# Attention passes: the two halves of the exponentials added on GpSimd, and remainder and bias made in place

## Chip, core and metric

One core of a Trainium2 chip runs the whole kernel. The metric is the device time of one execution in microseconds. The kernel before takes 25358.17 us, the median of 3 runs (25355.9 to 25366.09).

## What is computed

The kernel is a chain of layers on an image of 128 channels and 224 x 224 points. The change touches the first of them, attention within each row of the image and, separately, within each column, with 8 heads of 16 channels:

```
qkv = conv1x1(x, qkv_w, qkv_b).reshape(b, 3, HEADS, HD, h, w)
scores = einsum('bhdiw,bhdix->bhiwx', q, k) * SCALE + bias
attn = softmax(scores, axis=-1)
out = einsum('bhiwx,bhdix->bhdiw', attn, v).reshape(b, c, h, w)
```

The columns' pass has the same form with the other axis and other weights. Both results pass on to a depthwise convolution, two Mamba scans, a global attention, an MLP and a third Mamba scan, none of which is changed.

## The kernel before

Each layer is a phase of its own, with all engines joined at its end. `attention_phase` is called twice, for rows (tiles named `ah_`) and for columns (`av_`). It works on pairs of lines, 112 pairs in a pass. TensorE, ScalarE and VectorE each run `iteration(m, q)` for m from -3 to 112: the first and last few are written out, and the ones between are a loop whose body holds four iterations. In an iteration there are 16 slots; the table `ATTN_SLOTS` sets at which slot a step stands, the same for every pair. Iteration m does the following for several pairs at once:

- TensorE makes the transposed scores of pair m (`scores_t`, L1340, one head of one line in each slot, in two matmuls for the two halves of the keys) and ScalarE takes their exponentials into `pt` (`exponential`, L1158), which holds for each of 16 units two halves of 112 keys by 224 queries.
- TensorE makes the plain scores of pair m+1 (`scores`, L1354, two units in a slot during the first eight), VectorE their maxima (`maximum`, L1257), splits them in three bf16 parts (`split_maxima`), TensorE transposes those (L1403), VectorE copies them out (`spread_maxima`, L1275), and SyncE sends them by DMA into the stacked operand (`lift`, L1048). The transposed scores of the next pair wait for that DMA (`lifted`).
- `products` (L1369) makes numerators (`NUM`, weights `va`, the values) and denominators (`DEN`, weights `ones`) of a line in four quarters of eight matmuls, those of line 0 of pair m at slots 9 to 12, those of line 1 at slots 0 to 3 of the next iteration. A quarter sums over both halves of the keys. An f32 matmul shows as two records in the profile. The last one raises `pv_done`.
- VectorE takes the reciprocal of the denominators (`normalize`, L1296) and multiplies (L1299) into `on`; ScalarE adds the bias from there into `obuf` (`finished`, L1190).
- Queries and keys of pair m+3 go to `full`, and are split in three bf16 parts: ScalarE the first (`first_parts`, L1172), VectorE the remainder into `rest` (`rests`, L1286), ScalarE the second (`second_parts`, L1176), VectorE the third (`third_parts`, L1290). SyncE stacks them by twelve DMAs a pair.

GpSimd has only copies: `take_q` (L1102) and `take_v` (L1106) bring input lines to TensorE's operands, `put` (L1110) brings a finished pair back into the block of 28 lines. A block is 14 pairs; its code is a loop of two pairs, run four times, and six pairs written out. Every engine runs its own list in order, and waits at semaphores.

## Time and profile before

| | |
|---|---|
| median of 3 runs | 25358.17 us |
| the profiled execution | 25358.77 us, its span 25357.1 us |
| TensorE, VectorE, GpSimd busy over the span | 82%, 89%, 72% |
| horizontal pass | from 0 to about 2557 us |
| vertical pass | from there to about 5093 us |

The profile is of one execution. Busy time of TensorE is that of its matmuls; a matmul's weight load is a record of its own. An idle time in square brackets stands ahead of an instruction, with what ended it.

### The profile page before, as it was taken

The numbers are of one execution on the slowest core, as the hardware profiler recorded it, in microseconds if no ns is written. First come the engines' busy times: TensorE is split into PE (matmuls) and PEld (weight loads), VectorE is DVE, ScalarE is ACT, GpSimd is POOL, SyncE is SP. The second block draws the span as 40 slices with busy tenths as digits, with TensorE's granted clock in tenths as the row PEclk, the third lists the DMA queues.
The fourth block names the chain that finished last, engine by engine and source line by source line (L and its number), as shares of the span: only waits on it lengthen the run. The fifth ranks groups of instructions, "written<-read, shape, count | busy, mean of one in ns | idle before, by whom it ended". The sixth has DMA issues, their size and how long they took to land. (4 is left out here: it accounts for less than half of the span.)

```text
span 25357.1 us, 442842 instructions
## 1 busy us (share of the span) xinstructions
PE 20833.7 (82%) x104302; PEld 7898.7 (31%) x104302; DVE 22546.6 (89%) x27363; ACT 15649.8 (62%) x24791; POOL 18242.7 (72%) x15394
## 2 busy tenths in 40 slices
PE   7888788888888888887888888888778888888887
PEld 4444444443222222222222222222432222222222
DVE  7777777788999999998999999999868888888988
ACT  4555455514666666666666666666766666666666
POOL 0000111115999999998999999999758888888888
PEclk9999999999999999998888888888889999999999
DMA  5555788742111111111111111111341111111111
GB/s 84 85 85 78 84 84 84 78 101 68 35 36 36 36 36 36 35 37 35 39 39 39 39 39 39 39 39 38 99 132 32 32 31 32 32 31 31 32 32 30
DMA packets 1444871, 1299.49 MB, mean 51 GB/s; under 512 B 638384, under 2 KB 1060528, under 8 KB 1443312
## 3 DMA queue, kind: packets, MB, share of 16 engines
q1 hardware_dynamic: 1436384, 1259.61, 25.5%
q0 software_dynamic: 7056, 25.69, 0.2%
q14 instruction: 1130, 9.26, 0.1%
q8 instruction: 301, 4.93, 0.1%
HBM read 303.02 MB, written 206.05 MB: 20 GB/s over the span
## 5 line engine op out<-in xcount | busy, mean ns | idle before, releaser
L442 POOL TENSOR_TENSOR chunked_hc<-chunked_hs,chunked_cc 128x512 f32<-128x512 f32 x3136 | 3945.2, 1279 | 721.5 <-PE chunked_psY L812 368.4
L442 POOL TENSOR_TENSOR backward_hc<-backward_hs,backward_cc 128x512 f32<-128x512 f32 x3136 | 3939.7, 1273 | 279.7 <-DVE backward_hs L661 251.2
L442 POOL TENSOR_TENSOR forward_hc<-forward_hs,forward_cc 128x512 f32<-128x512 f32 x3136 | 3923.0, 1270 | 174.1 <-DVE forward_hs L664 148.3
L664 DVE TENSOR_TENSOR_SCAN chunked_hs<-chunked_da,chunked_hs,chunked_psX 128x512 f32<-128x512 f32 x3136 | 3974.4, 1270 | 0.0
L661 DVE TENSOR_TENSOR_SCAN backward_hs<-backward_da,backward_hs,backward_psX 128x512 f32<-128x512 f32 x3136 | 3971.7, 1269 | 0.0
L664 DVE TENSOR_TENSOR_SCAN forward_hs<-forward_da,forward_hs,forward_psX 128x512 f32<-128x512 f32 x3136 | 3968.9, 1268 | 0.0
L561 ACT ACTIVATE backward_da<-backward_psD,backward_decay 128x512 f32<-128x512 f32 x3136 | 2078.0, 684 | 1143.1 <-PE backward_psD L791 1064.9
L649 DVE TENSOR_TENSOR chunked_psX<-chunked_bb,chunked_psX 128x512 f32<-128x512 f32 x3136 | 2119.0, 678 | 735.5 <-PE chunked_psX L799 694.1
L561 ACT ACTIVATE forward_da<-forward_psD,forward_decay 128x512 f32<-128x512 f32 x3136 | 2071.3, 684 | 1012.2 <-PE forward_psD L791 966.5
L561 ACT ACTIVATE chunked_da<-chunked_psD,chunked_decay 128x512 f32<-128x512 f32 x3136 | 2066.2, 683 | 943.1 <-PE chunked_psD L791 914.1
L649 DVE TENSOR_TENSOR backward_psX<-backward_bb,backward_psX 128x512 f32<-128x512 f32 x3136 | 2109.0, 675 | 187.4 <-PE backward_psX L799 173.5
L649 DVE TENSOR_TENSOR forward_psX<-forward_bb,forward_psX 128x512 f32<-128x512 f32 x3136 | 2105.3, 674 | 185.6 <-PE forward_psX L799 147.8
L799 PE MATMUL forward_psX<-forward_stack,forward_lanes 96*128 96x512 bf16 x4704 | 1704.1, 419 | 356.9 <-DVE forward_hs L664 350.0
L799 PE MATMUL backward_psX<-backward_stack,backward_lanes 96*128 96x512 bf16 x4704 | 1722.2, 423 | 307.3 <-DVE backward_hs L661 301.3
L791 PE MATMUL backward_psD<-backward_stack,backward_lanes 96*128 96x512 bf16 x3136 | 1332.9, 425 | 696.9 <-ACT backward_da L561 480.9
L791 PE MATMUL forward_psD<-forward_stack,forward_lanes 96*128 96x512 bf16 x3136 | 1319.2, 421 | 667.8 <-ACT forward_da L561 426.2
L791 PE MATMUL chunked_psD<-chunked_stack,chunked_lanes 96*128 96x512 bf16 x3136 | 1248.5, 398 | 752.1 <-ACT chunked_da L561 338.4
L799 PE MATMUL chunked_psX<-chunked_stack,chunked_lanes 96*128 96x512 bf16 x4312 | 1488.2, 393 | 348.0 <-DVE chunked_hs L664 347.7
L1110 POOL COPY ah_xb<-ah_obuf 128x448 f32 (+1 forms) x112 | 66.2, 591 | 2286.3 <-ACT ah_obuf L1190 2286.3
L1158 ACT ACTIVATE ah_pt<-ah_psT 112x448 f32<-112x448 f32 x1792 | 941.3, 540 | 1071.6 <-PE ah_psT L1340 1058.7
L1158 ACT ACTIVATE av_pt<-av_psT 112x448 f32<-112x448 f32 x1792 | 941.5, 541 | 1037.1 <-PE av_psT L1340 1024.1
L1110 POOL COPY av_xb<-av_obuf 128x448 f32 (+1 forms) x112 | 121.1, 1081 | 2014.9 <-ACT av_obuf L1190 2014.9
(342 smaller groups left out, 44672.7 us busy)
## 6 DMA issues: line engine op xcount, KB each, us to landing
ah_st<-ah_parts SPq DMA_DIRECT2D x1344, 112.0 KB, 4.4
av_st<-av_parts SPq DMA_DIRECT2D x1344, 112.0 KB, 4.7
forward_stack<-forward_parts SPq DMA_DIRECT2D x2352, 64.0 KB, 2.0
backward_stack<-backward_parts SPq DMA_DIRECT2D x2352, 64.0 KB, 2.0
chunked_stack<-chunked_parts SPq DMA_DIRECT2D x2352, 64.0 KB, 2.0
le_hin<-h_att SPq DMA_DIRECT2D x28, 1120.0 KB, 5.8
le_vin<-v_att SPq DMA_DIRECT2D x28, 1120.0 KB, 5.8
forward_xin<-x SPq DMA_DIRECT2D x98, 257.0 KB, 2.8
```

The lines of the kernel that those rows point to most:

```text
L442: eng.tensor_tensor(hc[:, u % SUMS, :], hs[:, u, :], cc[p][:, :], ALU.mult).then_inc(c_done, 1)
L561: eng.activation(da[:, v % DECAYS, :], psD[bank(f"rep{v}", m, p)][:, :], ACT.Exp, scale=decay[:, v:v + 1]).then_inc(drained, 1)
L649: eng.tensor_tensor(psX[u % XREPS][:, :], bb[p][:, :], psX[u % XREPS][:, :], ALU.mult).then_inc(product_done, 1)
L661: eng.tensor_tensor_scan(hs[:, u, ::-1], da[:, u % DECAYS, ::-1], source[:, ::-1], hs[:, u, 0:1], ALU.mult, ALU.add).then_inc(scan_done, 1)
L664: eng.tensor_tensor_scan(hs[:, u, :], da[:, u % DECAYS, :], source[:, :], hs[:, u, T - 1:T], ALU.mult, ALU.add).then_inc(scan_done, 1)
L791: eng.matmul(psD[bank(f"rep{v}", m, p)][:, :], lanes[:, s, :], stack[:, b, r, 0, :], start=True, stop=True).then_inc(filled, 1)
L799: mm = eng.matmul(psX[u % XREPS][:, :], lanes[:, s, :], stack[:, b, r, 1, :], start=True, stop=True)
L1110: eng.tensor_copy(lines(tile, r), two(obuf[p])).then_inc(line_out, 1)
L1158: eng.activation(pt[:, u, :, :], psT[u % 2][0:HALF, :, :], ACT.Exp).then_inc(p_ready, 1)
```

## The change

The two halves of the exponentials of a unit are added on GpSimd (`add_halves`) into `both`, a ring of 11 tiles, and the denominators take the sum: one matmul for each unit instead of two. The remainder overwrites `full` instead of `rest`, the normalized output goes to `obuf` directly and gets its bias there, and some setup tiles share memory with others. Waits are moved accordingly.

```diff
-        tb1 = sb("tb1", [C, SIDE], BF16)
-        tb2 = sb("tb2", [C, SIDE], BF16)
-        tf = [sb(f"tf{i}", [C, SIDE]) for i in (0, 1)]
-        rest = sb("rest", [C, 2, W2])
-        on = sb("on", [C, W2])
+        both = sb("both", [C, 11, SIDE])
+        tf = [both[:, i, :] for i in (0, 1)]
+        tb1, tb2 = parts[0][:, 0, 0, 0:SIDE], parts[0][:, 0, 1, 0:SIDE]
+        both_ready = sem("both_ready")
...
+            def add_halves(n, l):
+                for u in range(8 * l, 8 * l + 8):
+                    need(eng, p_ready, 16 * n + u + 1)
+                    if u == 0:
+                        need(eng, pv_done, 2 * n)
+                    if u == 11:
+                        need(eng, pv_done, 2 * n + 1)
+                    eng.tensor_tensor(both[0:HALF, u % 11, :], pt[:, u, 0, :], pt[:, u, 1, :], ALU.add).then_inc(both_ready, 1)
...
                     for j in (0, 1):
                         par = (n0 + j) % 2
+                        add_halves(n0 + 2 * k + j + 1, 0)
                         take_q(n0 + 2 * k + j + QA, (par + QA) % 2, buf, 4 * k + 2 * j + 2 * QA)
                         take_v(n0 + 2 * k + j + VA, (par + VA) % 2, buf, 4 * k + 2 * j + 2 * VA)
+                        add_halves(n0 + 2 * k + j + 1, 1)
                         put(n0 + 2 * k + j, par, buf, 4 * k + 2 * j)
...
             def queries(n):
                 need(eng, q_filled, n + 1)
-
-                need(eng, rest_ready, n)
+                need(eng, part3_ready, n)
...
-                eng.activation(parts[p][:, 1, :, :], rest[:, :, :], ACT.Copy).then_inc(part2_ready, 1)
+                eng.activation(parts[p][:, 1, :, :], full[:, :, :], ACT.Copy).then_inc(part2_ready, 1)
...
             def finished(n, p):
                 need(eng, norm_done, 2 * n + 2)
-                need(eng, line_out, n - 1)
-                eng.activation(obuf[p][:, :], on[:, :], ACT.Identity, bias=W["bv"]).then_inc(obuf_ready, 1)
+                eng.activation(obuf[p][:, :], obuf[p][:, :], ACT.Identity, bias=W["bv"]).then_inc(obuf_ready, 1)
...
             def keys(n):
                 need(eng, k_filled, n + 1)
-                need(eng, rest_ready, n)
-                need(eng, part1_ready, n)
+                need(eng, part2_ready, n)
+                need(eng, part3_ready, n)
...
-                eng.tensor_tensor(rest[:, :, :], full[:, :, :], parts[p][:, 0, :, :], ALU.subtract).then_inc(rest_ready, 1)
+                eng.tensor_tensor(full[:, :, :], full[:, :, :], parts[p][:, 0, :, :], ALU.subtract).then_inc(rest_ready, 1)
...
-                eng.tensor_tensor(parts[p][:, 2, :, :], rest[:, :, :], parts[p][:, 1, :, :],
+                eng.tensor_tensor(parts[p][:, 2, :, :], full[:, :, :], parts[p][:, 1, :, :],
...
-                need(eng, obuf_ready, n)
-                eng.tensor_tensor(on[:, SIDE * l:SIDE * l + SIDE], rec[:, :], psO[l][:, NUM, :],
+                need(eng, line_out, n - 1)
+                eng.tensor_tensor(obuf[p][:, SIDE * l:SIDE * l + SIDE], rec[:, :], psO[l][:, NUM, :],
                                   ALU.mult).then_inc(norm_done, 1)
...
-                for a in (0, 1):
+                if what == NUM:
+                    for a in (0, 1):
+                        for j in range(4):
+                            eng.matmul(psO[l][32 * j:32 * j + 32, NUM, :], va[p][:, 2 * l + a, j, s, :],
+                                       pt[:, 8 * l + 2 * j + s, a, :], start=(s == 0 and a == 0),
+                                       stop=(s == 1 and a == 1))
+                else:
+                    if s == 0:
+                        need(eng, both_ready, 16 * n + 8 * l + 8)
                     for j in range(4):
-                        lhsT = va[p][:, 2 * l + a, j, s, :] if what == NUM else ones[:, s, :]
-                        mm = eng.matmul(psO[l][32 * j:32 * j + 32, what, :], lhsT, pt[:, 8 * l + 2 * j + s, a, :],
-                                        start=(s == 0 and a == 0), stop=(s == 1 and a == 1))
+                        mm = eng.matmul(psO[l][32 * j:32 * j + 32, DEN, :], ones[:, s, :],
+                                        both[0:HALF, (8 * l + 2 * j + s) % 11, :], start=(s == 0), stop=(s == 1))
```

The six pairs of a block that are written out get the two calls of `add_halves` in the same places, and so does the first pair, ahead of the first block.

On GpSimd, two pairs of those written out, at the end of the first block, stood like this before (`xq`, `xv` are the operands of the projections, `xb` the block):

```order
L1102 COPY ah_xq<-ah_xb 128x448 [waits ah_k_filled]
L1106 COPY ah_xv<-ah_xb 128x448 [waits ah_v_filled]
L1110 COPY ah_xb<-ah_obuf 128x448 [waits ah_obuf_ready]
L1102 COPY ah_xq<-ah_xb 128x448 [waits ah_k_filled,ah_blk_loaded1]
L1106 COPY ah_xv<-ah_xb 128x448 [waits ah_v_filled]
L1110 COPY ah_xb<-ah_obuf 128x448 [waits ah_obuf_ready]
```

The same place with the change, the first of these pairs (`both` is the ring of sums, `pt` the exponentials):

```order
L1121 TENSOR_TENSOR ah_both<-ah_pt 112x224 [waits ah_pv_done,ah_p_ready]
L1121 TENSOR_TENSOR ah_both<-ah_pt 112x224 [waits ah_p_ready] x7
L1102 COPY ah_xq<-ah_xb 128x448 [waits ah_k_filled]
L1106 COPY ah_xv<-ah_xb 128x448 [waits ah_v_filled]
L1121 TENSOR_TENSOR ah_both<-ah_pt 112x224 [waits ah_p_ready] x3
L1121 TENSOR_TENSOR ah_both<-ah_pt 112x224 [waits ah_pv_done,ah_p_ready]
L1121 TENSOR_TENSOR ah_both<-ah_pt 112x224 [waits ah_p_ready] x4
L1110 COPY ah_xb<-ah_obuf 128x448 [waits ah_obuf_ready]
```

The input copies now stand behind eight additions of the next pair, and the copy out behind another eight. On TensorE, the end of an iteration (slots 10 to 13) before:

```order
L1369 MATMUL ah_psO<-ah_pt,ah_va 32x224 x8
L1403 MATMUL ah_psM<-ah_identb,ah_mxp 24x112 [waits ah_m_ready,ah_max_split]
L1403 MATMUL ah_psM<-ah_identb,ah_mxp 24x112 x3
L1340 MATMUL ah_psT<-ah_st 128x224 [waits ah_p_ready]
L1340 MATMUL ah_psT<-ah_st 128x224
L1369 MATMUL ah_psO<-ah_pt,ah_ones 32x224 x8
L1340 MATMUL ah_psT<-ah_st 128x224 [waits ah_p_ready]
L1340 MATMUL ah_psT<-ah_st 128x224
L1369 MATMUL ah_psO<-ah_pt,ah_ones 32x224 x8
```

And with the change:

```order
L1386 MATMUL ah_psO<-ah_pt,ah_va 32x224 x8
L1427 MATMUL ah_psM<-ah_identb,ah_mxp 24x112 [waits ah_m_ready,ah_max_split]
L1427 MATMUL ah_psM<-ah_identb,ah_mxp 24x112 x3
L1357 MATMUL ah_psT<-ah_st 128x224 [waits ah_p_ready]
L1357 MATMUL ah_psT<-ah_st 128x224
L1393 MATMUL ah_psO<-ah_both,ah_ones 32x224 [waits ah_both_ready]
L1393 MATMUL ah_psO<-ah_both,ah_ones 32x224 x3
L1357 MATMUL ah_psT<-ah_st 128x224 [waits ah_p_ready]
L1357 MATMUL ah_psT<-ah_st 128x224
L1393 MATMUL ah_psO<-ah_both,ah_ones 32x224 x4
```

The places are the same; each denominator quarter has four matmuls instead of eight, and the first of a line waits for the sums.

## Rows read from the trace of the kernel before

**Rows 1.** Windows, both passes: busy us (x records), granted clock, DMA share, GB/s.

```profile
60.00:2555.00 2495.00, 2150.65 (x23288) 1155.35 (x23288) 1870.93 (x3130) 1299.59 (x2458) 176.88 (x329) 0.96 0.54 82
2640.00:5072.00 2432.00, 2078.55 (x23042) 1131.42 (x23046) 1872.97 (x3112) 1290.02 (x2440) 400.79 (x328) 0.97 0.80 82
```

**Rows 2.** Groups of instructions by line, 300 to 2500 us: denominators.

```profile
L1369 PE MATMUL ah_psO<-ah_pt,ah_ones 112*32 112x224 f32 x6304 | 382.7, 361 | 0.0
```

**Rows 3.** Timeline of TensorE, one pair: start, duration, line, [idle ahead].

```profile
1361.83 0.36 PE L1340 MATMUL ah_psT<-ah_st 120*128 120x224 bf16 x2 [0.65 <-DMA ah_st<-ah_mxs]
...
1366.34 0.96 PE L1369 MATMUL ah_psO<-ah_pt,ah_ones 112*32 112x224 f32 x16
...
1368.81 1.02 PE L1381 MATMUL ah_psP<-ah_xq,ah_w 128*128 128x448 f32 x2
...
1378.28 0.96 PE L1369 MATMUL ah_psO<-ah_pt,ah_ones 112*32 112x224 f32 x16
...
1380.36 0.56 PE L1340 MATMUL ah_psT<-ah_st 120*128 120x224 bf16 x4
1381.44 0.36 PE L1340 MATMUL ah_psT<-ah_st 120*128 120x224 bf16 x2 [0.52 <-ACT ah_pt L1158]
1382.47 0.37 PE L1340 MATMUL ah_psT<-ah_st 120*128 120x224 bf16 x2 [0.66 <-DMA ah_st<-ah_mxs]
```

**Rows 4.** Timeline of VectorE, the same pair.

```profile
1367.84 1.16 DVE L1257 TENSOR_REDUCE ah_mx<-ah_psS 112x2 f32<-112x448 f32 x2 [0.42 <-PE ah_psS L1354]
1370.26 3.89 DVE L1257 TENSOR_REDUCE ah_mx<-ah_psS 112x2 f32<-112x448 f32 x7 [1.27 <-PE ah_psS L1354]
...
1378.26 1.08 DVE L1286 TENSOR_TENSOR ah_rest<-ah_full,ah_parts 128x896 f32<-128x896 f32 x1
1379.26 0.60 DVE L1275 CAST ah_mxs<-ah_psM 24x448 bf16<-24x448 f32 x1
1380.99 1.09 DVE L1290 TENSOR_TENSOR ah_parts<-ah_rest,ah_parts 128x896 bf16<-128x896 f32 x1 [1.12 <-ACT ah_parts L1176]
```

**Rows 5.** Timeline of TensorE at a return of its loop, horizontal pass.

```profile
1406.05 0.53 PE L1340 MATMUL ah_psT<-ah_st 120*128 120x224 bf16 x2 [3.61 <-issue]
...
1407.25 1.71 PE L1369 MATMUL ah_psO<-ah_pt,ah_va 112*32 112x224 f32 x14
...
1411.67 1.56 PE L1369 MATMUL ah_psO<-ah_pt,ah_va 112*32 112x224 f32 x16
```

**Rows 6.** One line's instructions, two a pair: ns min/median/max, first and last start.

```profile
L1385 PEld LDWEIGHTS ah_psP<-ah_xq,ah_w x198: 190/191/193, 304.1 to 2489.5; 128*128 128x128 f32 x198
...
L1385 PEld LDWEIGHTS av_psP<-av_xq,av_w x210: 190/191/193, 2717.1 to 4984.2; 128*128 128x128 f32 x105
```

**Rows 7.** DMA queues, packets, MB, share: 1317 to 1406 us, then 3800 to 4400.

```profile
q8 instruction: 9, 0.15, 0.9%
...
q14 instruction: 5, 0.04, 0.0%
```

**Rows 8.** TensorE at about 985 and 1007 us; window 986.3 to 989.7.

```profile
984.27 0.36 PE L1340 MATMUL ah_psT<-ah_st 120*128 120x224 bf16 x2 [0.60 <-ACT ah_pt L1158]
985.49 0.37 PE L1340 MATMUL ah_psT<-ah_st 120*128 120x224 bf16 x2 [0.85 <-DMA ah_st<-ah_mxs]
...
1007.02 0.36 PE L1340 MATMUL ah_psT<-ah_st 120*128 120x224 bf16 x2 [0.66 <-DMA ah_st<-ah_mxs]
...
986.30:989.70 3.40, 3.40 (x30) 1.61 (x30) 2.47 (x6) 0.77 (x2) 0.00 (x0) 0.50 0.96 154
```

**Rows 9.** Window of one pair, as rows 1; additions of a later stage.

```profile
1361.80:1382.47 20.67, 18.41 (x208) 10.09 (x209) 16.76 (x29) 11.67 (x22) 1.56 (x3) 1.00 0.65 92
...
L1844 POOL TENSOR_TENSOR kv_kvf<-kv_kvw,kv_w x392: 627/635/694, 18027.0 to 18552.0; 128x256 f32<-128x256 f32 x196
```

**Rows 10.** Two-operand work of VectorE, and a GpSimd copy, as rows 6.

```profile
L1106 POOL COPY av_xv<-av_xb x112: 983/1881/1914, 2596.4 to 5032.4; 128x448 f32 x64, 128x448 f32<-128x448 f32 x48
...
L1286 DVE TENSOR_TENSOR av_rest<-av_full,av_parts x112: 1082/1084/1585, 2614.0 to 5030.6; 128x896 f32<-128x896 f32 x112
...
L1950 DVE TENSOR_TENSOR kv_kvw<-kv_kvn,kv_w x98: 1211/1216/1834, 18025.8 to 18548.6; 128x1024 f32<-128x1024 f32 x98
```

More of the change, by code:

```diff
@@ L1124, in one_block @@
                     n = n0 + r
+                    if has(n + 1):
+                        add_halves(n + 1, 0)
                     for ahead, take in ((QA, take_q), (VA, take_v)):
@@ L1131, in one_block @@
                             take(n + ahead, (n + ahead) % 2, nxt, 2 * (r + ahead - PB))
+                    if has(n + 1):
+                        add_halves(n + 1, 1)
                     put(n, n % 2, buf, 2 * r)
@@ L1141, in _ @@
             take_q(4, 0, xb[0], 8)
+            for l in (0, 1):
+                add_halves(0, l)
             for b in range(BLOCKS):
@@ L1312, in iteration @@
                     if u == at_slot["norm1"] and has(m - 1):
-                        normalize(m - 1, 1)
+                        normalize(m - 1, 1 - p, 1)
                     if u == at_slot["rests"] and has(m + 3):
@@ L1320, in iteration @@
                     if u == at_slot["norm0"] and has(m):
-                        normalize(m, 0)
+                        normalize(m, p, 0)
             run(eng, iteration)
```

2 lines of the change are left out of this document (1 added, 1 removed).

## The prediction

> **What bounds the kernel now.** I first read busy time by stage. The change touches only the two attention passes, and both load TensorE most: 2150.65 of 2495 us in the horizontal pass, 2078.55 of 2432 in the vertical one, against 1870.93 and 1872.97 for VectorE, while GpSimd is busy for 176.88 and 400.79 us [rows 1]. Each pass handles 112 pairs of lines. A busy share does not say which wait ends last, so I went to one undisturbed pair in time order. It begins with the first transposed score at 1361.83 and ends with the same one at 1382.47: 20.64 us [rows 3]. The reader should see three stretches there.
>
> First, the denominators of the second line: two quarters of 16 matmul records, about 0.9 us each from start to next start, while VectorE waits 0.42 us and then 1.27 us before its maxima [rows 3, 4]. Here TensorE is late and VectorE waits. Second, seven maxima run back to back (3.89 us): VectorE is the bound. Third, from 1378.28 on, TensorE has the two denominator quarters of the first line and four more pairs of scores, with waits of 0.52 us for ScalarE and 0.66 us for a DMA [rows 3]. That DMA carries the split maxima; it can only follow remainder (1378.26, 1.08 us) and spread (1379.26, 0.60 us) on VectorE [rows 4]. So the end of a pair is set by VectorE and a DMA, not by TensorE.
>
> Then I compared pairs. The mean horizontal pair takes (2489.5 - 304.1)/98 = 22.30 us, the vertical one (4984.2 - 2717.1)/104 = 21.80 us [rows 6]. The horizontal excess, 98 x (22.30 - 20.64) = 163 us, sits almost wholly in one pair of four: at each return of TensorE's loop of four pairs it stands 3.61 us with nothing to wait for but its own instructions, and afterwards 14 records take 1.71 us, against 16 in 0.96 of an ordinary quarter [rows 3, 5]. One horizontal loop pass of 89 us shows nine instruction fetches on queue 8; 600 us of the vertical pass, seven such passes, show none [rows 7]. The same loop thus fits TensorE's instruction store in one place and misses it in the other: its length is at the limit. The stretch has 24 returns, 163/24 = 6.8 us each; the whole horizontal pass has 25.
>
> **The change, part by part.** *Fewer matmuls.* Denominators occupy 382.7 us over 99 pairs, 3.87 us a pair [rows 2]; half of that, 1.9 us, goes from TensorE. Where it goes from decides. In the second line's two quarters TensorE saves 2 x 0.45 = 0.9 us. After the first saving the slot takes 1.13 us, less than its two maxima (1.16 us) [rows 4], and with two score banks TensorE then stands about 0.3 us for a bank. Bounds: 0.42 us (only the first VectorE idle closes) and 0.9 us; I take 0.6 us, for which one of the two savings is whole and the other loses about 0.3. In the first line's quarters the other 0.9 us is saved ahead of a wait: remainder, spread and DMA are no earlier for it, so it is worth nothing and becomes idle time. The idle before the next pair grows from 0.52 + 0.66 = 1.18 us to about 2.1 us. Late next there is the DMA of the maxima, as before.
>
> *Shorter loop.* A pair has 208 matmul records [rows 9], each with its weight load. It loses 32 of both, so a pass of four pairs drops from 1664 to 1408, plus a handful for the new wait. If a loop of the old length misses at one place and fits at another, one shorter by 15% should fit at both. Bounds: 0 and 25 x 6.8 = 170 us. I take 160 us, near the upper end, because in the vertical pass the longer loop already ran without any fetch.
>
> *Sixteen additions a pair on GpSimd.* No addition of 112x224 is in the trace. The nearest is 128x256 at 635 ns [rows 9], or 224/256 x 635 = 556 ns; the copies that a VectorE instruction delays take 1881 instead of 983 ns [rows 10], so the upper bound is nearly twice, 1.06 us. At 0.56 us there are 8.9 us of additions beside 176.88 x 3/329 = 1.6 us of copies (horizontal) or 400.79 x 3/328 = 3.7 us (vertical) [rows 1]: 10.5 to 12.6 us of 20.6. Deadlines: the first eight wait for the previous line's denominators, some 6.4 us into the pair (the projection start, 1368.81, less 0.45 for the shortened quarter and 0.1 for the semaphore), end near 11.3 us with the exponentials and are read at about 16; the last five follow the first line's denominators at about 17, end near 21.6, just behind the last exponential, and are read near 24.5. Three microseconds of slack each: no cost on this path. Queued behind them on GpSimd, the copy to the query input waits until about 12 us, for a projection 15 us later, and the copy out moves back by some 5 us; the store that needs it is three pairs behind, about 60 us. Both at nothing.
>
> *Port waits.* What the additions can delay is VectorE's two-operand work from SBUF: remainder (1082 normally, 1585 ns at worst beside copies) and third part. In a later stage such an instruction rises from 1216 to 1834 ns, about one GpSimd instruction of 635 ns [rows 10]. Additions 8 to 10 run at about 14.9 to 16.6 us of the pair, and remainder wants to start at about 15.9, on the path. Bounds: 0, and 2 x 0.56 = 1.1 us. I take 0.2 us, the rest of one addition, near the lower end because third part (from about 18.6) meets only one.
> By the Trainium skill, SBUF — State Buffer, "Who interferes with whom", a VectorE instruction with two SBUF inputs and a GpSimd instruction that reads SBUF exclude each other, and the second to issue blocks fully. By that rule the sum would hold half an addition, 0.28 us, for each of the two and come to 25289 us; the trace agrees in kind, in its 1834 against 1216 ns.
>
> *In place.* Remainder overwrites its input, and the bias is added in the output buffer. The instructions are the same in number and form. The next queries now wait for the third part of the pair before, which starts at 1380.99 [rows 4], while the next queries cannot come before their projection at 1368.81 + 20.64 = 1389.45 [rows 3]; normalizing waits for a copy out of two pairs ago. Nothing.
>
> *The clock.* Here the idle that I left behind matters. At 984 us one horizontal pair ended with waits of 0.60 and 0.85 us instead of 0.52 and 0.66; TensorE's granted clock stood at 0.50 (1.2 GHz) from 986.3 to 989.7, instead of 1.00 (2.4 GHz) as in an ordinary pair [rows 8, 9], and the pair that began at 985.49 ended at 1007.02, 21.53 us instead of 20.64: 0.9 us more [rows 8]. About 2.1 us of idle is more than that 1.45, so such drops must be expected; what else decides whether one comes is not in the rows. Bounds: in no pair, 0; in every pair, 0.9 us. I take every second pair, 0.45 us, the middle, as no row is nearer to one end.
>
> **The sum** per pair: -0.6 + 0.2 + 0.45 = +0.05 us; for 220 pairs (224 less a few at the ends) +11 us. With -160 us for the returns: -149 us. Against this execution's own time, 25358.77 us (span 25357.1), that gives **25210 us**; the median of the runs, 25358.17, differs by 0.6 us.
>
> **Rivals.** (1) *The clock holds.* Then a pair gains 0.6 - 0.2 = 0.4 us, 88 us in all, and the time is 25359 - 160 - 88 = 25111; 25067 if the port costs nothing either. For it: before, 1.18 us of idle leave the clock at 1.00 [rows 3, 9]. Against it: one pair where little more did not [rows 8].
> (2) *Slower: the clock drops in every pair, and for longer.* After a loop return 16 records still take 1.56 us more than five microseconds on [rows 5]. If each pair loses twice 0.9 us, less the 0.4 of gain, 220 x 1.4 = 308 us outweigh the 160 and the time is 25507; with one short drop in each pair it is 25359 - 160 + 220 x 0.5 = 25309. It decides from (160 + 88)/(220 x 0.9) = 1.25 such drops a pair on. For it: the new idle comes in every pair. Against it: the next pair begins with dense work, and the one short drop ended after 3.4 us.
> By the Trainium skill, TensorE: Matmul & The Clock Gate, "A second HAM failure mode: psum-queue depth-cycling", a kernel whose TensorE idles briefly between groups of matmuls swings between the two clocks and pays at each swing. By that rule, with a swing in each pair, the time is 25309; the trace agrees for the one pair and not for the others.
> (3) *The loop still misses.* Then the sum keeps only +11 us, 25370, or -88, 25271, with a steady clock. For it: the length of the store is not in the rows, only that the old loop is at its edge.
> (4) *GpSimd becomes the bound.* At 1.06 us an addition the vertical pair has 17.0 + 3.7 = 20.7 us of GpSimd work; every tenth more costs 1.6 us a pair, 180 us over that pass. From about 0.9 us the deadlines above fail. Against it: all additions in the trace scale to 0.5 to 0.6 us.
> That the change doesn't do what it says is excluded: the order shows eight additions before each use and half of the denominator matmuls.
>
> **How the numbers follow.** Returns cured and drops in about half of the pairs, 25150 to 25290: 0.45. Rival 1, 25060 to 25150: 0.23. Returns cured but nearly a drop a pair, or port waits of 0.5 us more, 25290 to 25385: 0.14. Rival 3: 0.09. Slower by rivals 2 and 4: 0.09. The range 25070 to 25385 leaves out about 0.15. A measurement of this kernel can tell 0.2% (51 us) from no change, so "faster" is below 25308: 0.45 + 0.23 + 0.03 of the third case + 0.03 of rival 3 = 0.74. "Same", up to 25409: 0.10 + 0.05 = 0.15. "Slower": 0.11.
>
> **What would show it.** Right: no fetches on queue 8 in the horizontal loop and no 3.61 us stand at its return; denominators in 8 records for each quarter, waiting for no addition; maxima of the second line closing up; at a pair's end TensorE idle of about 2 us on the maxima's DMA, and a granted clock of 0.50 behind it in many pairs; remainder some tenths above 1.08 us. Wrong: denominators that wait for GpSimd; fetches that stay; additions well over 0.6 us; a clock that never drops, or is at half most of the time.

## Result and profile after

The change takes 25283.87 us, the median of 9 runs (25276.54 to 25307.69), against 25363.79 for the kernel before beside it: a ratio of 0.9971, 95% interval 0.9961 to 0.9981. Forecast were -149 us; measured are -80. The profiled execution took 25290.78 us, 68.0 us less than that of before, and its phases (from the end of one to the end of the next) put this together in a way that the prediction had not foreseen (the last column is the prediction's -160 us and +0.05 us a pair, split by pass):

| phase | before, us | change, us | difference | forecast |
|---|---|---|---|---|
| horizontal pass | 2555.8 | 2477.0 | -78.8 | about -154 |
| vertical pass | 2536.7 | 2674.3 | +137.6 | about +5 |
| third Mamba scan, last phase | 6608.0 | 6476.7 | -131.3 | 0 |
| all others | | | +4.2 | 0 |

The two passes that the change touches are 59 us slower together. The gain comes from a phase whose code is the same in both kernels. First the passes, by stage (answers to [rows 1]):

```profile
60.00:2477.00 2417.00, 2088.69 (x19704) 1068.57 (x19704) 1906.45 (x3130) 1292.51 (x2458) 1356.10 (x2122) 0.91 0.58 83
2560.00:5150.00 2590.00, 2144.33 (x19682) 1088.47 (x19680) 1983.93 (x3121) 1291.64 (x2457) 1498.01 (x2121) 0.87 0.75 77
```

TensorE has some 15% fewer records, and yet its busy share of the passes hardly falls (86 and 83%, from 86 and 85): its granted clock is 0.91 and 0.87, where it was 0.96 and 0.97. The denominators themselves did halve, from 6304 records to 3272 (grouped by line, 300 to 2500 us; answers to [rows 2]):

```profile
L1393 PE MATMUL ah_psO<-ah_both,ah_ones 112*32 112x224 f32 x3272 | 239.4, 365 | 0.1
```

TensorE was idle ahead of them for 0.1 us in all, so they did not wait for additions. One pair of TensorE in time order (answers to [rows 3]):

```profile
1363.41 0.59 PE L1393 MATMUL ah_psO<-ah_both,ah_ones 112*32 112x224 f32 x8
1363.93 0.36 PE L1357 MATMUL ah_psT<-ah_st 120*128 120x224 bf16 x2
1364.23 0.59 PE L1393 MATMUL ah_psO<-ah_both,ah_ones 112*32 112x224 f32 x8
1364.76 0.80 PE L1357 MATMUL ah_psT<-ah_st 120*128 120x224 bf16 x4
1366.46 0.37 PE L1357 MATMUL ah_psT<-ah_st 120*128 120x224 bf16 x2 [0.91 <-ACT ah_pt L1177]
1367.95 0.36 PE L1357 MATMUL ah_psT<-ah_st 120*128 120x224 bf16 x2 [1.12 <-DMA ah_st<-ah_mxs]
1368.17 0.56 PE L1371 MATMUL ah_psS<-ah_st 117*128 117x224 bf16 x4
1368.71 1.72 PE L1386 MATMUL ah_psO<-ah_pt,ah_va 112*32 112x224 f32 x16
...
1371.60 1.22 PE L1386 MATMUL ah_psO<-ah_pt,ah_va 112*32 112x224 f32 x16
```

The first line's denominators are short, and the two waits behind them are 0.91 + 1.12 = 2.03 us (forecast 2.1). Then 16 records of numerators take 1.72 us, where a quarter takes 0.96 otherwise. The window there shows why: the granted clock is at its lower level, 1.2 GHz (0.50, but for the window's ends):

```profile
1368.70:1372.10 3.40, 3.40 (x31) 1.76 (x34) 2.26 (x5) 0.82 (x2) 0.69 (x2) 0.51 0.91 158
```

Counted over the clock's records, such a fall begins in 91 of 104 steady pairs of the horizontal pass (those away from its ends) and in all 90 of the vertical one; before it was 26 of 101, 25 of them at loop returns, and 20 of 97. A horizontal pair without a fall takes 20.08 us (median), one with a fall 21.28; a vertical one, always with a fall, takes 22.99.

The returns of TensorE's loop behave as forecast (DMA queues, 100 to 2450 us: packets, MB, share; before, then the change):

```profile
q8 instruction: 235, 3.85, 0.8%
```

```profile
q8 instruction: 14, 0.23, 0.1%
```

The vertical pass has a second loss. Its split of the maxima, four small VectorE instructions ahead of the DMA that ends the pair, by form, 2800 to 4900 us, before:

```profile
L1265 DVE TENSOR_TENSOR av_mxr<-av_mx,av_mxp 112x32 f32<-112x32 f32 x97 | 18.7, 192 | 3.4
...
L1263 DVE CAST av_mxp<-av_mx 112x32 bf16<-112x32 f32 x97 | 17.6, 181 | 3.3
```

and with the change:

```profile
L1282 DVE TENSOR_TENSOR av_mxr<-av_mx,av_mxp 112x32 f32<-112x32 f32 x91 | 53.6, 589 | 3.1
L1280 DVE CAST av_mxp<-av_mx 112x32 bf16<-112x32 f32 x91 | 38.2, 420 | 3.1
L1284 DVE CAST av_mxp<-av_mxr 112x32 bf16<-112x32 f32 x91 | 36.5, 401 | 3.1
L1286 DVE TENSOR_TENSOR av_mxp<-av_mxr,av_mxp 112x32 bf16<-112x32 f32 x91 | 33.8, 372 | 3.1
```

The four took 181 + 192 + 181 + 192 = 746 ns (the two rows left out are alike) and take 1782: 1.04 us more ahead of the DMA in each pair, of which e3 below finds about 0.7 in the pair's length. VectorE and GpSimd in time order show what they run beside:

```profile
3859.36 1.01 POOL L1102 COPY av_xq<-av_xb 128x448 f32<-128x448 f32 x1
...
3860.31 1.03 POOL L1106 COPY av_xv<-av_xb 128x448 f32<-128x448 f32 x1
3860.93 0.45 DVE L1280 CAST av_mxp<-av_mx 112x32 bf16<-112x32 f32 x1
3861.29 1.36 POOL L1121 TENSOR_TENSOR av_both<-av_pt 112x224 f32<-112x224 f32 x2
3861.41 0.60 DVE L1282 TENSOR_TENSOR av_mxr<-av_mx,av_mxp 112x32 f32<-112x32 f32 x1
3862.04 0.65 DVE L1284 CAST av_mxp<-av_mxr 112x32 bf16<-112x32 f32 x1
```

GpSimd's instructions follow each other without a gap, and each small one of VectorE ends about where one of GpSimd ends. By the Trainium skill, SBUF — State Buffer, "Who interferes with whom", casts too can take the ports that VectorE shares with GpSimd, and the first to issue holds them for its whole instruction; the trace agrees, 181 against 401 and 420 ns. The prediction had looked for this only at remainder and third part, which have two inputs.

The horizontal pass is spared this by its copies. GpSimd in one of its pairs:

```profile
1359.04 0.56 POOL L1102 COPY ah_xq<-ah_xb 128x448 f32 x1
1359.54 0.56 POOL L1106 COPY ah_xv<-ah_xb 128x448 f32 x1
1360.24 0.66 POOL L1121 TENSOR_TENSOR ah_both<-ah_pt 112x224 f32<-112x224 f32 x1
1361.74 0.66 POOL L1121 TENSOR_TENSOR ah_both<-ah_pt 112x224 f32<-112x224 f32 x1 [0.83 <-ACT ah_pt L1177]
```

The two copies take 0.56 us each there, 1.01 and 1.03 in the vertical pass. So here the second line's additions come one by one as ScalarE finishes the exponentials, with idle time between them, and of the split only the first cast is longer (0.25 us on average).

The last phase: ScalarE at the return of its loop of two chunks, before and with the change:

```profile
20144.84 1.33 ACT L561 ACTIVATE chunked_da<-chunked_psD,chunked_decay 128x512 f32<-128x512 f32 x2 [1.64 <-PE chunked_psD L791]
20146.08 0.62 ACT L519 ACTIVATE chunked_parts<-chunked_steps_x 128x512 bf16<-128x512 f32 x1
```

```profile
20185.99 1.33 ACT L561 ACTIVATE chunked_da<-chunked_psD,chunked_decay 128x512 f32<-128x512 f32 x2 [1.59 <-DVE chunked_hs L664]
20189.29 0.63 ACT L519 ACTIVATE chunked_parts<-chunked_steps_x 128x512 bf16<-128x512 f32 x1 [1.98 <-issue]
```

With the change ScalarE stands there and waits for nothing but its own instructions; queue 14 has 505 packets of instructions from 18960 to 25000 us instead of 275. ScalarE loses time, and yet the phase is shorter; with that goes that TensorE's clock is at 0.50 for 778 us of the phase instead of 1014.

### The profile page after: what moved, and what is told of

The parts are those of the page before. It is cut to its first block and busy times, and to the rows that moved or that the text cites. A ratio compares the mean times of both kernels' runs of the same rounds, so it can differ in the third digit from the quotient of the medians.

```text
span 25288.9 us, 434296 instructions
## 1 busy us (share of the span) xinstructions
PE 20695.5 (82%) x97134; PEld 7732.7 (31%) x97134; DVE 22687.6 (90%) x27363; ACT 15629.2 (62%) x24791; POOL 20517.5 (81%) x18978
## 5 line engine op out<-in xcount | busy, mean ns | idle before, releaser
L1121 POOL TENSOR_TENSOR av_both<-av_pt 112x224 f32<-112x224 f32 x1792 | 1185.0, 688 | 1084.3 <-PE av_psO L1393 707.1
L1121 POOL TENSOR_TENSOR ah_both<-ah_pt 112x224 f32<-112x224 f32 x1792 | 1190.5, 690 | 1041.9 <-PE ah_psO L1393 771.4
```

The costliest lines, as they stand in the source:

```text
L1121: eng.tensor_tensor(both[0:HALF, u % 11, :], pt[:, u, 0, :], pt[:, u, 1, :], ALU.add).then_inc(both_ready, 1)
```

## The experiments

**Theory A:** the first line's freed denominators leave TensorE idle at the end of a pair, its clock falls for that, and this outweighs the saving; beside it the additions hold up the split in the vertical pass. **Rival B:** the additions on GpSimd are the cause of all of it, by holding up VectorE. A table of all runs comes first. A ratio is to the kernel before on the same chip; its median there is 25305.55 (e9 to e11) to 25371.59 us (e1 to e4), so times of different groups are compared by their ratios. Passes and last phase are from one profiled execution of each run; *idle* is TensorE's waits over 0.15 us around the end of a pair, the median of pairs without a fall (with, where all have one), and behind it the pairs with a fall of the clock.

| run | ratio to before, 95% interval | horizontal, us | vertical, us | last phase, us | idle and falls, horizontal | vertical |
|---|---|---|---|---|---|---|
| before | | 2555.8 | 2536.7 | 6608.0 | 1.33, 26 of 101 | 1.33, 20 of 97 |
| change | 0.9971, 0.9961 to 0.9981 | 2477.0 | 2674.3 | 6476.7 | 1.94, 91 of 104 | 2.74, 90 of 90 |
| e1 | 0.9848, 0.9832 to 0.9865 | 2367.3 | 2492.4 | 6445.7 | 1.49, 28 of 106 | 1.51, 39 of 92 |
| e2 | 0.9898, 0.9881 to 0.9914 | 2368.6 | 2615.8 | 6453.7 | 1.48, 24 of 106 | 2.00, 71 of 93 |
| e3 | 1.0021, 1.0010 to 1.0032 | 2579.5 | 2679.7 | 6449.3 | 1.47, 34 of 100 | 2.01, 61 of 91 |
| e4 | 0.9952, 0.9936 to 0.9969 | 2567.5 | 2581.4 | 6449.7 | 1.24, 32 of 100 | 1.25, 32 of 94 |
| e5 | 0.9883, 0.9866 to 0.9899 | 2413.1 | 2519.8 | 6476.2 | 1.80, 26 of 106 | 1.81, 49 of 95 |
| e6 | 0.9955, 0.9938 to 0.9971 | 2564.0 | 2533.9 | 6470.4 | 1.33, 31 of 100 | 1.30, 28 of 96 |
| e7 | 0.9898, 0.9881 to 0.9914 | 2367.2 | 2461.3 | 6609.8 | 1.48, 27 of 106 | 1.49, 32 of 92 |
| e8 | 0.9989, 0.9979 to 0.9999 | 2602.8 | 2577.0 | 6477.8 | 0.68, 24 of 99 | 0.68, 11 of 95 |
| e9 | 0.9875, 0.9858 to 0.9891 | 2361.4 | 2516.1 | 6452.3 | 1.64, 29 of 105 | 1.93, 36 of 92 |
| e10 | 0.9773, 0.9757 to 0.9789 | 2245.6 | 2370.0 | 6473.9 | 0.88, 2 of 109 | 0.89, 18 of 85 |
| e11 | 0.9926, 0.9910 to 0.9943 | 2474.1 | 2546.5 | 6471.5 | 2.04, 91 of 104 | 1.91, 87 of 96 |
| e12 | 0.9925, 0.9909 to 0.9942 | 2459.0 | 2429.6 | 6614.6 | 0.73, 25 of 105 | 0.73, 18 of 96 |

**e1, additions for the second line only.** The calls of `add_halves(..., 0)` go, and line 0 keeps both halves:

```diff
+                elif l == 0:
+                    for a in (0, 1):
+                        for j in range(4):
+                            mm = eng.matmul(psO[l][32 * j:32 * j + 32, DEN, :], ones[:, s, :],
+                                            pt[:, 8 * l + 2 * j + s, a, :], start=(s == 0 and a == 0),
+                                            stop=(s == 1 and a == 1))
```

> Only the second line of a pair (denominators at the start of the next pair) is added on GpSimd, 8 additions a pair; the first line's denominators, ahead of the wait for the maxima's DMA, are 32 matmuls as before. Theory A (the freed denominators of the first line leave TensorE idle at the end of the pair, and its clock falls in nearly every pair for it): the mean granted clock of the horizontal pass returns from 0.89 to 0.95 or more, its pairs to 20.0 to 20.3 us, the pass from 2477 to about 2290 us; the vertical pass keeps what the additions cost in the split of its maxima and gains the clock, 2674 to about 2560 us. Attention 4850 us against 5151; the time about 25000 us if the last phase stays at 6477 us, 25130 us if it returns to 6608. Rival B (the additions on GpSimd hold VectorE, and the clock falls for that): only half of it goes with half of the additions, clock about 0.92 in both passes, pairs about 20.8 and 22, attention 5040 us, time 25180 us. No instruction fetches in the loop of either pass (1536 records of a pass of four pairs).

Measured 24986.5 us. The falls in the horizontal pass drop from 91 to 28, its undisturbed pairs are at 20.09 us, as A has it; the 28 falls that stay make the pass 77 us longer than expected. The vertical pass is 68 us shorter than expected: with half of the additions GpSimd works in step with the exponentials instead of in a row, and the split is back at its old times (the first cast 284 ns, the others 181 to 200).

**e2, the freed time filled with work.** All additions stay; the matmuls of line 0 are made twice:

```diff
-                    for j in range(4):
-                        mm = eng.matmul(psO[l][32 * j:32 * j + 32, DEN, :], ones[:, s, :],
-                                        both[0:HALF, (8 * l + 2 * j + s) % 11, :], start=(s == 0), stop=(s == 1))
+                    for h in (0, 1) if l == 0 else (s,):
+                        for j in range(4):
+                            mm = eng.matmul(psO[l][32 * j:32 * j + 32, DEN, :], ones[:, h, :],
+                                            both[0:HALF, (8 * l + 2 * j + h) % 11, :], start=(h == 0), stop=(h == 1))
```

> All 16 additions stay, and each of the first line's 16 denominator matmuls is made twice (same result), so that TensorE has as much work at the end of a pair as before. Theory A: the clock of the horizontal pass is 0.95 or more, its pairs 20.1 to 20.5 us, the pass about 2300 us; vertical pairs lose the clock drops and keep the split's port waits of 1.0 us, about 21.5 us, the pass about 2580 us; attention 4880 us, the time 25020 us, or 25150 us with a last phase of 6608 us. Adding work to TensorE makes the kernel faster. Rival B (additions on GpSimd are the cause): nothing gets better, the clock stays at 0.87 to 0.89, the pairs at 21.3 and 22.9 us or longer, the time 25290 to 25350 us. No instruction fetches in either loop.

Measured 25113.33 us, 93 above the expected. More work on TensorE makes the kernel 170 us faster than the change, though every addition is still made. B falls for the horizontal pass: falls go from 91 to 24. In the vertical pass, where the split is still held up, the idle stays at 2.0 and falls come in 71 of 93 pairs.

**e3, additions made and not used.** TensorE waits for them and then takes `pt`, 32 matmuls a line:

```diff
+                    for a in (0, 1):
                         for j in range(4):
                             mm = eng.matmul(psO[l][32 * j:32 * j + 32, DEN, :], ones[:, s, :],
-                                            both[0:HALF, (8 * l + 2 * j + s) % 11, :], start=(s == 0), stop=(s == 1))
+                                            pt[:, 8 * l + 2 * j + s, a, :], start=(s == 0 and a == 0),
+                                            stop=(s == 1 and a == 1))
```

> All additions are made and TensorE waits for them, but the denominators come from the exponentials as before (32 matmuls a line; the sums are not used). It prices the additions alone. Theory A: clock of the passes as before (0.96 and 0.97); horizontal pairs 20.64 plus 0.25 us for remainder and third part, and the loop's return costs 6.8 us again (fetches on queue 8 at each of 25 returns): pass 2580 us; vertical pairs 20.9 plus 1.0 us of the split: pass 2640 us. Attention 5220 us, time 25490 us with a last phase of 6608 us, 25360 us with 6477. Rival B: clock about 0.88 in both passes as in the change, pairs 22 and 23 us, attention 5350 us or more, time 25500 to 25620 us.

Measured 25422.08 us (the profiled execution took 25364.98, the fastest of eight). It prices the additions alone: horizontal pairs 20.70 to 20.76 us against 20.63, vertical ones without a fall 21.53 against 20.81. So the additions cost 0.1 and 0.7 us a pair. The fetches at the horizontal loop's return are back (233 packets on queue 8). Theory A expected the vertical clock as before, and this failed: falls came in 61 of 91 vertical pairs, as the held-up split also lengthens TensorE's idle, to 2.0 us. With them the vertical pass, 2679.7 us, is as long as in the change (2674.3): there B is right that the additions alone suffice.

**e4, in-place edits alone:** no `add_halves`, denominators from `pt` as in e3 but with no wait for sums.

> Only the remainder and the bias in place: no additions, denominators as before. Both theories: attention as before, 2556 and 2537 us within 10 us, with the fetches at the horizontal loop's return. Time 25359 us within 15 us if the last phase takes 6608 us as before. If the last phase depends on nothing but where its code lies, it may differ here by up to 130 us although nothing in it is changed; ScalarE's idle time after its loop's branch (0.2 us before, 2.5 us in the change) then differs with it.

Measured 25258.95 us. Horizontal pairs are at 20.62, those of before, and the last phase is at 6449.7: its gain, 158 us here, comes with edits of the attention that save no time there. The vertical pass misses the expectation by 45 us. TensorE now stands for fetches at six returns of its loop, 27 us in all; but it does so at seven in e6, whose vertical pass is no longer than that of before, so what lengthens it here stays open.

**e5, additions for the first line only,** the mirror image of e1.

> The mirror image of the line-1 variant: only the first line of a pair is added on GpSimd, the second line's denominators are 32 matmuls as before. As many matmuls go as there (16 a pair), and as many additions are made. Theory A: what goes stands ahead of the wait for the maxima's DMA, so nothing gets shorter, the idle of 2 us at the end of each pair stays and the clock falls behind it: horizontal pairs 21.4 to 22 us (20.63 plus about 1.0 of the fall), pass 2480 to 2540 us with the loop's fetches gone; vertical pairs also take the additions' hold on the split of the maxima (0.9 us), 22.5 to 23 us, pass about 2760 us. Attention 5250 us against 4860 of the line-1 variant, time 25360 us: 380 us apart for the same number of matmuls. Rival B (it is the number of additions or of matmuls that counts): within 60 us of the line-1 variant, about 24990 us. No instruction fetches in the loops.

Measured 25045.59 us: a miss of 310 us, and in its simple form theory A falls here. The idle is as long as could be feared, 0.91 + 0.89 us:

```profile
1381.53 0.36 PE L1351 MATMUL ah_psT<-ah_st 120*128 120x224 bf16 x2 [0.91 <-ACT ah_pt L1171]
1382.79 0.36 PE L1351 MATMUL ah_psT<-ah_st 120*128 120x224 bf16 x2 [0.89 <-DMA ah_st<-ah_mxs]
```

and yet the clock falls in only 26 of 106 horizontal pairs: in the first seven, and then mostly in two neighbours out of twelve. Two smaller steps of the expectation missed, too: an undisturbed pair does get shorter, by 0.21 us (20.63 to 20.42, against the 0.54 of e1), and eight additions hardly hold up the split (its first cast takes 0.30 us in the vertical pass, the rest is as before).

e5 differs from the change in two ways: the second line's denominators are whole, and the DMA comes 0.23 us sooner, as remainder (1.08 instead of 1.21 us) and the first cast (0.18 instead of 0.25) are not held up. The DMA does not explain the falls: 18 of the change's steady horizontal pairs begin behind waits of 1.78 to 1.84 us in all, as in e5, and the clock falls in 15 of them; in e5 it falls in 17 of the 56 pairs with such waits.

**e6 and e7, one wait moved.** What makes the last phase faster? The prediction had put the in-place edits at nothing; they freed memory (rival M, in the expectations below) and took one wait out of ScalarE's program. e6 is before, with the wait for `line_out` made by VectorE and not by ScalarE; e7 is e1, with that wait put back on ScalarE, where it never has to wait:

```diff
             def finished(n, p):
                 need(eng, norm_done, 2 * n + 2)
-                need(eng, line_out, n - 1)
...
                 need(eng, obuf_ready, n)
+                need(eng, line_out, n - 1)
                 eng.tensor_tensor(on[:, SIDE * l:SIDE * l + SIDE], rec[:, :], psO[l][:, NUM, :],
```

> The kernel before with one edit: the wait for the copy out of two pairs ago is made by VectorE ahead of normalizing and no more by ScalarE ahead of the bias. Buffers, computation and all other orders are those of before; ScalarE's program gets shorter by this one wait per pair, as in the change. Theory P (the last phase depends on where ScalarE's code lies): ScalarE fetches instructions at the return of the last phase's loop, its idle time after the branch is 2.4 us instead of 0.2, the phase takes 6445 to 6480 us instead of 6608, the time is 25200 to 25240 us. Rival M (it is the memory freed by the in-place edits, other addresses of the buffers): the last phase stays at 6608 us and the time at 25365 us.

> The line-1 variant, with the redundant wait for the copy out put back into ScalarE's program ahead of the bias (VectorE keeps its own, so it never has to wait there). Theory P: ScalarE's code lies as in the kernel before, its idle after the loop branch of the last phase returns to 0.2 us and the phase to 6608 us; attention as in the line-1 variant, 4860 us; time 25140 us. Rival M: nothing moves, phase 6446 us, time 24985 us.

Measured 25221.31 and 25078.33 us, with last phases of 6470.4 and 6609.8. Queue 14 has 498 packets of the last phase (19000 to 24900 us) in e6 and 265 in e7; ScalarE's pause behind its loop's branch is 2.41 and 0.18 us (median). TensorE's clock is at 0.50 for 761 and 1027 us of the phase. One wait in ScalarE's program of another phase switches it both ways, by 138 us from before to e6 and by 164 from e1 to e7; rival M falls. The runs whose ScalarE pauses have last phases of 6446 to 6478 us; what makes up these 32 us was not tested. (The vertical pass of e7 is 31 us shorter than that of e1, with 32 falls instead of 39; nothing in the runs says why.) By the Trainium skill, Runtime: NRT & Kernel Launch, "Instruction fetch mechanics", a branch to code that is no longer held makes the engine wait for a fetch, and code is fetched in blocks; the trace agrees in the wait, 2.41 against 0.18 us, and no run here shows the blocks.

**e8, four more matmuls in e1,** one column group of line 0 made twice.

> The line-1 variant with four more matmuls (some 0.45 us) ahead of the first line's first denominators: one of its four column groups is made twice, with the same result. Theory A: the clock still falls in about 27 in 100 horizontal and 38 in 100 vertical pairs of the line-1 variant, 1.2 us each; less idle at the end of the pair brings fewer of these falls, while an undisturbed pair grows by 0 to 0.2 us. From 70 falls in both passes to under 40: attention 4800 to 4870 us, time 24930 to 25000 us. Rival B: work added to TensorE only costs, 0.3 to 0.45 us a pair, time 25050 to 25090 us. The loop of four pairs has 1600 records: a return of the fetches would show that its limit lies between 1536 and 1600.

Measured 25312.45 us. Half of the expectation came: with 0.68 us of idle the falls nearly vanish outside loop returns (11 of 95 vertical pairs). The other half, a pair hardly longer, did not:

```profile
1362.89 1.51 PE L1385 MATMUL ah_psO<-ah_pt,ah_ones 112*32 112x224 f32 x7
...
1365.28 0.37 PE L1351 MATMUL ah_psT<-ah_st 120*128 120x224 bf16 x2
```

The quarter takes 1365.28 - 1362.89 = 2.39 us instead of 0.90: four matmuls into the same 32 columns cost 1.5 us, not 0.45, and every pair grows by just that, from 20.09 to 21.59. (They also sum into the same place in PSUM one after the other; the run does not separate the two.) And the fetches are back in the horizontal loop (231 packets). A pass of the loop, four pairs, shows 1727 records of all kinds, that of e1 1663: in the horizontal pass the limit lies between.

**e9 and e10, the idle filled with work that has to be done anyway.** The query projection moves from slot 3 of an iteration to slot 14 of the one before, in the change (e9) and in e1 (e10):

```diff
-                    if u == at_slot["queries"] and has(m + 3):
-                        project_queries(m + 3, 1 - p)
+                    if u == at_slot["queries"] and isinstance(m, int) and m == -3:
+                        project_queries(0, 1 - p)
+                    if u == 14 and has(m + 4):
+                        project_queries(m + 4, p)
```

> The change with one step of TensorE moved and nothing added: the projection of the queries (about 1 us) no longer stands in the middle of the pair, among the maxima, but at its end, ahead of the last wait for ScalarE and of the wait for the maxima's DMA. Theory A, as it stands after the line-0 variant (what counts is how long TensorE idles at the end of a pair: falls followed 1 pair in 4 at 1.5 us, 1 in 4 to 1 in 2 at 1.8, 7 in 8 at 1.95, all at 2.7): the idle of the change shrinks from 1.95 to about 1.0 us in the horizontal pass, falls from 91 of 104 pairs to under 30, pairs from 21.3 to 20.1 to 20.3 us, pass from 2477 to about 2365 us; vertical idle from 2.74 to about 1.8, falls in half of the pairs, pass from 2674 to about 2610 us. Time 25284 - 176 = 25110 us. Rival C (the load of TensorE over a whole pair decides, wherever the idle stands): work and idle of a pair are the same as in the change, so falls, pairs and the time stay, 25284 us.

> The line-1 variant with the same move. Theory A: idle at the end from 1.5 to about 0.6 us, falls from 28 of 106 and 39 of 92 pairs to about 10 and 20, 1.2 us each: attention from 4860 to about 4815 us, the time 24940 us. Rival C: as the line-1 variant, 24987 us. Rival D (the projection is more than the idle there and delays the pair, as the four matmuls did that were added to the first line's denominators): undisturbed pairs longer than 20.1 us by 0.3 or more, time 25050 us.

Measured 24988.75 and 24737.7 us, 121 and 202 below what A expected. In e9 nothing is added or left out; undisturbed horizontal pairs take 20.09 us as in the change (20.08), and the falls go from 91 of 104 to 29 of 105 and from 90 of 90 to 36 of 92. Rival C, by which the load over the pair alone decides, falls. The end of a pair in e9:

```profile
1363.33 0.80 PE L1357 MATMUL ah_psT<-ah_st 120*128 120x224 bf16 x4 [0.67 <-ACT ah_pt L1177]
1363.97 1.00 PE L1405 MATMUL ah_psP<-ah_xq,ah_w 128*128 128x448 f32 x2
1365.04 0.37 PE L1357 MATMUL ah_psT<-ah_st 120*128 120x224 bf16 x2
1366.29 0.37 PE L1357 MATMUL ah_psT<-ah_st 120*128 120x224 bf16 x2 [0.89 <-DMA ah_st<-ah_mxs]
```

Here the waits together are still 1.64 us, and 1.93 in the vertical pass, as in e11 (1.91), where 87 of 96 pairs fall; but two microseconds of work stand between them, while in the change it is one pair of scores. So with the same work in a pair it counts where the waits stand, more than their sum; e5, with its waits as close as in the change and few falls, shows that this alone is not the rule either. In e10 the end is denser still:

```profile
1375.14 0.93 PE L1405 MATMUL ah_psP<-ah_xq,ah_w 128*128 128x448 f32 x2
1375.91 0.36 PE L1351 MATMUL ah_psT<-ah_st 120*128 120x224 bf16 x2
1377.11 0.37 PE L1351 MATMUL ah_psT<-ah_st 120*128 120x224 bf16 x2 [0.84 <-DMA ah_st<-ah_mxs]
```

Two falls are left in 109 horizontal pairs (those of the vertical pass come in pairs of 22 to 27 us, as in before), and the clock of the passes is 1.00 and 0.96:

```profile
60.00:2240.00 2180.00, 1965.18 (x21450) 1053.19 (x21454) 1890.99 (x3128) 1295.33 (x2456) 793.78 (x1223) 1.00 0.64 92
2270.00:4610.00 2340.00, 2010.59 (x21472) 1073.73 (x21476) 1926.42 (x3183) 1300.94 (x2463) 940.51 (x1230) 0.96 0.82 87
```

That was expected; that an undisturbed pair also falls from 20.09 to 19.26 us was not. The place that the projection left lies in the stretch where VectorE waits for TensorE [rows 3, 4], so the move shortens that, too; e12 tests it. e10 is the fastest version, 2.3% below before.

**e11, additions behind the split,** in the change:

```diff
+                    if u == 8 and has(n + 1):
+                        need(eng, max_split, 4 * n + 8)
                     if u == 11:
```

> The change with one more wait on GpSimd: the second line's additions start only when VectorE has split the maxima. Theory: in the vertical pass the four small instructions of the split, which took 1.78 us beside additions that follow each other without a gap, return to at most 1.0 us (the copy to the value input can still meet the first), the pair loses 0.8 us, the idle at its end goes from 2.7 to about 2.0, and some falls of the clock go with it: vertical pairs from 23.0 to 21.9 to 22.2 us, pass from 2674 to about 2590 us. Horizontal pairs, where the additions did not meet the split, stay at 21.3 us. Time 25200 us. Rival: the additions only meet something else later (remainder, third part, or denominators that now wait for them), and the pass stays within 20 us of 2674.

Measured 25126.48 us. The split is back at 376 + 192 + 181 + 192 = 941 ns; the vertical pass takes 2546.5 us, 128 less, more than the 84 expected. Horizontal pairs stay at 21.3. Falls still come in 87 of 96 vertical pairs, but shorter ones: the clock is low for 457 us from 2700 to 4950 us instead of 584.

**e12, the move alone,** in before.

> The kernel before with the projection of the queries moved to the end of the pair and nothing else: what of the 570 us between before and the line-1 variant with the move is the move alone? In an undisturbed pair of before, TensorE's late stretch at the second line's denominators loses the projection behind it only after the stretch has ended for VectorE, so it should gain less than with the shorter denominators. Theory: TensorE is late by 20.63 - 19.25 = 1.38 us a pair, to which halving the second line's denominators brings 0.54 (the line-1 variant) and the move the rest; alone the move brings 0.5 to 0.85 us, horizontal pairs 19.8 to 20.1 us; the loop keeps its 1664 records and its fetches (6.5 us at each of 25 returns); the last phase stays at 6608 us. Attention 5092 - 220 x 0.65 = 4950 us, time 25215 us. Rival: the move is worth something only with the additions (it fills the idle that they leave), time 25340 us. Rival: the move alone brings all of the 1.38 us and the additions nothing but the end of the fetches, time 25060 us.

Measured 25144.96 us, 70 below the expected; a pair takes 19.78 us, at the short end of the expected range, and both rivals fall. The move alone is worth 0.85 us a pair, e1 alone 0.54, and both together 20.63 - 19.26 = 1.37: they add up. The fetches stay (243 packets), as does the last phase.

## Why the prediction missed

- **Loop returns, -160 us: right.** The horizontal pairs at a return took 27.35 us on average and take little more than their neighbours now: 25 x (27.35 - 20.63) = 168 us. Runs with 1408 or 1536 records of matmuls and loads in a pass of the loop show no fetches at any return, those with 1600 or 1664 at every return of the horizontal loop.
- **The second line's denominators, -0.6 us a pair: right** (-0.54 by e1). The first line's were taken as worth nothing; alone they are worth 0.21 us (e5), but beside the second line's nothing is left of it, as undisturbed pairs take 20.08 us in the change and 20.09 in e1.
- **GpSimd: right in effect.** An addition takes 0.69 us on average instead of 0.56, and no denominators wait.
- **Port waits, +0.2 us: failed at its place.** For the horizontal pass it was 0.1 (e3). The prediction followed one horizontal pair in time and none of the vertical pass, and it did not look at the split. In the vertical pass the copies take longer, the additions and they come in one row, and that row meets the split: +1.04 us by the rows, 0.7 us of the pair by e3, and 128 us of the pass, falls included, by e11. The bound of 1.1 us would have held it, at another instruction.
- **The clock, "every second pair, 0.45 us": failed.** The idle of 2.03 us was foreseen; how often the clock would fall behind it was not. Falls came in 91 of 104 and 90 of 90 pairs. In the horizontal pass one lengthens a pair by 1.2 us by the medians, not 0.9, and a steady pair takes 21.47 us on average, 1.39 above an undisturbed one: three times the 0.45. The half was chosen between two bounds for want of a row, and the one row with a fall was read as if waits of 1.45 us brought it. The same trace speaks against that: 25 other steady horizontal pairs of the kernel before begin behind waits of 1.40 to 1.48 us, and none has a fall. One of them, and the clock behind it:

```profile
1340.19 0.37 PE L1340 MATMUL ah_psT<-ah_st 120*128 120x224 bf16 x2 [0.59 <-ACT ah_pt L1158]
1341.41 0.36 PE L1340 MATMUL ah_psT<-ah_st 120*128 120x224 bf16 x2 [0.85 <-DMA ah_st<-ah_mxs]
...
1341.40:1361.80 20.40, 18.37 (x208) 10.01 (x208) 16.48 (x29) 11.67 (x22) 1.56 (x3) 1.00 0.67 93
```

By the Trainium skill, TensorE: Matmul & The Clock Gate, "A second HAM failure mode: psum-queue depth-cycling", a TensorE that idles briefly between groups of matmuls swings between its clocks and pays for it. With a swing in each pair, as the second rival takes it, the trace agrees in 181 of 194 pairs.

- **In place, 0: right for the passes, wrong for the kernel.** The last phase's -131 us was in no term, and without it the time would have been 25291 + 131 = 25422 us, 63 above before.

So the sum per pair, forecast at +0.05 us, was about +0.8 in the horizontal pass ((168 - 78.8)/111) and +1.24 in the vertical (137.6/111). The second rival, slower by a fall in each pair, is what happened in the passes. That the kernel became faster all the same, and came within 74 us of the forecast, is luck: the gain lies in a phase at which the prediction did not look.

What stays open: what, beside idle time at a pair's end, makes the clock fall. Filling that time (e2), keeping the matmuls there (e1) or moving work into it (e9) takes most falls away, so the idle has a part in them; e5 has almost the same idle and few falls. The falls in nine pairs of ten came only in the change and e11, where both lines' denominators are halved and the waits stand close together. Nor is it settled why a stop of ScalarE at its loop's return goes with fewer falls of TensorE's clock in the last phase.

## What to carry to other kernels

Work that is taken from an engine ahead of a wait becomes idle time, and for TensorE such idle time had a price here, in falls of its clock: before removing matmuls ahead of a wait, look for a step that can be moved there, as the projection of e10. Instructions that are added to an engine are priced by what they run beside, also at the small instructions on the path, and in each pass, as their timing differs. A single row is no threshold: look in the same trace for the cases where the same waits did nothing. And a comparison of whole times can rest on a phase that nobody changed: compare phase by phase.

## What the runs showed of the hardware

- TensorE's clock fell to 1.2 GHz in nine horizontal pairs of ten of the change, behind waits that together made about 2 us with 0.4 us of work between them, and in 2 of 109 in e10, behind 0.9 us. Waits of 1.78 to 1.84 us went with a fall in 15 of 18 pairs of the change and in 17 of 56 of e5.
- A 112x32 cast or subtraction of VectorE, 181 and 192 ns alone, took up to 0.65 us beside a row of GpSimd additions of 0.66 us each.
- One wait more or less in ScalarE's program of one phase switched a stop of 2.4 us at each loop return of another phase, and changed that phase by 138 us (e6) and 164 us (e7): it was shorter with the stops.
- TensorE's loop showed no fetches up to 1665 records of all kinds (e10). At 1727 to 1789 it fetched at every return of the horizontal loop, at 6.7 us a return in the kernel before; at the vertical loop's returns it fetched at none before, six in e4 and seven in e6, though e6 leaves TensorE's program as it was.
- Four f32 matmuls (eight records) into one group of 32 columns took 1.5 us, while sixteen records into four groups took 0.9.
